# Moving three small loads of a graph attention kernel from SyncE to ScalarE, with the first piece of x ahead of them

## What was changed

SyncE's first instruction becomes the load of the first piece of x, and its second the next piece. The loads of transposed W, of the two columns of a and of W go to ScalarE, in that order, ahead of its table load. The semaphores and all that wait for them stay as they are.

```diff
         @blk.sync
         def _(sp):
-            sp.dma_start(WT_sb, WT).then_inc(a_loaded, 16)
-            sp.dma_start(a_sb[:, 0:2], a_cols).then_inc(a_loaded, 16)
...
             def load_x(q):
                 sp.dma_start(xT_all[:, q * XP:(q + 1) * XP], xT[q]).then_inc(xT_loaded[q], 16)
 
-            load_x(0)
-            sp.dma_start(W_sb[:], W).then_inc(w_loaded, 16)
-            for q in range(1, 8):
+            for q in range(0, 8):
                 load_x(q)
...
         @blk.scalar
         def _(act):
+            act.dma_start(WT_sb, WT).then_inc(a_loaded, 16)
+            act.dma_start(a_sb[:, 0:2], a_cols).then_inc(a_loaded, 16)
+            act.dma_start(W_sb[:], W).then_inc(w_loaded, 16)
             act.preload_act_table_set("natural_log_exp_and_others")
```

## The computation

```python
h = input @ W                                   # 8192x128 @ 128x128
a_src = a[:OUT, 0]
a_dst = a[OUT:, 0]
e = leaky_relu((h @ a_src)[:, None] + (h @ a_dst)[None, :], negative_slope=0.2)
valid = (adj > 0) & (h.sum(axis=1) != 0)[None, :]     # adj is 8192x8192 int32
att = softmax(where(valid, e, -1e9), axis=1)
att = where(valid, att, 0.0)
L = valid.sum(axis=1)
top = att.max(axis=1)
attention = where(att >= 1e-4, att, 0.0) * L[:, None]
attention = where((top > 1e-4)[:, None], attention, 0.0)
y = elu(h + attention @ h)
out = layernorm(x + y)
```

## The kernel as it stood

| | before |
|---|---|
| median of 3 runs | 207.24 us (207.09 to 207.38) |
| profiled execution | 207.52 us, span of its slowest core 205.6 us |
| spans of the eight cores | 203.1 to 205.6 us |
| busy of the span: PE, DVE, ACT | 82%, 85%, 86% |
| granted TensorE clock, mean of a core | 0.906 to 0.939 |

### One profiled run, no edit

One profiled execution on the slowest core, in us unless ns is written; L12 is line 12 of the kernel. 1 busy time (PEld: TensorE's weight loads), 2 busy tenths in 40 slices (PEclk: granted clock), 3 DMA queues, 4 the chain that ended last, 5 costly groups with the idle time before them and its releaser, 6 DMA issues.

```text
span 205.6 us, 4748 instructions; the slowest of 8 cores (203.1 to 205.6 us)
## 1 busy us (share of the span) xinstructions
PE 169.2 (82%) x1752; PEld 138.1 (67%) x1752; DVE 174.1 (85%) x406; ACT 176.2 (86%) x492; POOL 12.2 (6%) x29
## 2 busy tenths in 40 slices
PE   1587604939635999999999999999999999999970
PEld 0124403837435678889888878888878888888860
DVE  0289999999999999959999999999999645758864
ACT  2039999999999999959999999999999879999511
POOL 7000100000000000000000000000000000110513
PEclk9999965885965599999999999999999999999995
DMA  2999966866989984987566789583550000000010
GB/s 58 313 316 306 346 185 263 293 222 234 309 273 303 306 265 169 352 275 239 182 244 223 252 295 268 214 293 118 204 209 3 0 5 0 13 3 13 26 29 26
DMA packets 8550, 39.29 MB, mean 191 GB/s; under 512 B 976, under 2 KB 3408, under 8 KB 4432
## 3 DMA queue, kind: packets, MB, share of 16 engines
q1 hardware_dynamic: 8528, 39.00, 57.5%
HBM read 38.47 MB, written 0.52 MB: 190 GB/s over the span
## 4 chain that ended last, share of the span: by engine, by line
PE 69%; ACT 17%; DVE 5%; issue 3%; DMA 3%; SPq 0%; POOLq 0%; POOL 0%; DVEq 0%; ACTq 0%
PE acc L458 56%; ACT C L601 9%; ACT WBD L628 6%; PE stat L406 6%; PE acc L387 5%; DMA xT_all<-xT 3%; DVE C L825 2%; PE stat L466 1%; DVE T L812 1%; PE rows L437 1%; PE rows L374 1%; DVE tab L815 0%; DVE V L807 0%; PE acc L426 0%; POOLq L87 0%
## 5 line engine op out<-in xcount | busy, mean ns | idle before, releaser
L458 PE MATMUL acc<-WBD,T 128*128 128x256 bf16 x512 | 114.5, 275 | 0.0
L614 ACT ACTIVATE above<-rows,tab 128x256 fp8e4<-128x256 f32 x256 | 102.3, 795 | 1.6 <-PE rows L437 1.6
L458 PE MATMUL acc<-WBD,C 128*128 128x256 bf16 x256 | 58.3, 278 | 2.1 <-issue 2.1
L458 PE MATMUL acc<-WBD,xT_all 128*128 128x256 bf16 x256 | 56.3, 273 | 0.0
L458 PEld LDWEIGHTS acc<-WBD,T 128*128 128x128 fp8e5 x512 | 50.5, 99 | 5.9
L807 DVE TENSOR_SCALAR V<-adj 128x2048 uint8<-128x2048 int32 x32 | 39.1, 1231 | 0.0
L387 PE MATMUL acc<-W_sb,xT_all 128*128 128x128 f32 x128 | 23.4, 346 | 13.8 <-ACT WBD L628 13.8
L601 ACT ACTIVATE C<-rows,tab 128x512 fp8e4<-128x512 f32 x40 | 24.2, 813 | 11.7 <-PE rows L365 11.5
L387 PEld LDWEIGHTS acc<-W_sb,xT_all 128*128 128x128 f32 x128 | 20.7, 249 | 17.5 <-issue 16.3
L628 ACT ACTIVATE WBD<-acc,DB 128x128 f32<-128x128 f32 x104 | 30.3, 632 | 0.5 <-PE acc L387 0.5
L458 PEld LDWEIGHTS acc<-WBD,C 128*128 128x128 fp8e5 x256 | 25.4, 99 | 7.4 <-issue 4.2
(11 more groups left out here) (95 smaller groups left out, 144.0 us busy)
## 6 DMA issues: line engine op xcount, KB each, us to landing
adj<-adj SPq DMA_DIRECT2D x32, 1024.0 KB, 7.3
xT_all<-xT SPq DMA_DIRECT2D x8, 512.0 KB, 10.2
xN<-x SPq DMA_DIRECT2D x1, 512.0 KB, 12.4
out<-xN SPq DMA_DIRECT2D x8, 64.0 KB, 1.5
accS<-WT SPq DMA_DIRECT2D x1, 64.0 KB, 2.0
W_sb<-W SPq DMA_DIRECT2D x1, 64.0 KB, 5.6
id_sb<-ident SPq DMA_DIRECT2D x1, 64.0 KB, 13.2
a_sb<-a_cols SPq DMA_DIRECT2D x1, 1.0 KB, 3.3
```

The source lines that it names most:

```text
L458: last = nc.tensor.matmul(acc_of(j)[:, side * 2 * F:(side + 1) * 2 * F], masks[:, i, t * P:(t + 1) * P].bitcast(fp8e5), moving[:, c, side, :],
L614: last = nc.scalar.activation(by_chunk(above[:, k % NA], k)[:, i, :].bitcast(fp8), thr[n][:, 0:BLOCKS[n]], ACT.Relu, scale=-BIG, bias=tab[ ...
```

## Forecast, written ahead of the run

The prediction took the start to be bound by x's arrival, then busy DMA engines, ScalarE from 26 to 56 us, and TensorE to the end. It summed 207.24 - 0.90 + 0.2 = 206.5 us, range 205.8 to 207.4 us.

## Measured

New time over old: 1.0138, so slower.

The change makes the kernel slower. It takes 210.31 us (median, 209.65 to 210.38) where the kernel before took 207.17 us beside it; the medians lie 3.14 us apart, and the ratio estimated over all the runs is 1.0138, 95% interval 1.0106 to 1.017. The profiled execution took 209.65 us, the fastest of its four, with spans of 205.8 to 207.9 us. All ratios, and the time given for the experiment in which x is held back, leave out runs in which one die was disturbed.

A forecast was written before the change was run, and what follows sets the result against it.

The forecast's parts named there:

- The first piece of x is what the chain waits for, and is issued 0.90 us earlier.: Kernel head: x's arrival binds; its first piece is issued at 0.73 us instead of 1.63 us, removing 0.90 us.
- The product of W and a is done long before.: Kernel head: this product, started at 4.54 us, is done long before the first product with x at 7.56 us.
- The loads run side by side and may delay each other: Kernel head: loads running together may delay each other; with a possibly different granted clock, 0.2 us taken off the gain.
- The strongest way to the other side: Kernel head: columns of a land late beside x, first product with x after 7.56 us; 207.7 us, slower chance 0.12.
- A shift at the head is carried to the end.: Head to end: DMA stream, ScalarE (26 to 56 us), then TensorE pass on the 0.90 us gained at the head.

## Afterwards

### Why the prediction was wrong

**The main cause.** The two small loads that the first product needs, transposed W and the columns of a, went to a second queue while the long pieces of x were issued beside them from the start. Packets of the two queues were served in equal numbers, so each small load let about one long piece of x past. In the mean over the cores the transposed W landed 3.2 us later than before, and the columns of a, which came 0.8 us behind it before, now came 2.2 us behind it. The product with a started at 6.9 to 9.0 us instead of 3.1 to 4.5 us, everything behind it on the chain followed, and the kernel took 210.31 us instead of 207.17 us. What shows it: with all loads on SyncE and x still first it took 206.77 us (before, beside it: 207.31 us). With the changed kernel's own ScalarE loads but the later pieces of x held until the columns of a had landed, the product with a started at 4.9 to 5.8 us. With the three small loads on ScalarE and x issued only at 1.95 us, behind two short loads, it started at 3.0 to 4.3 us, so ScalarE's queue is not slow by itself. With W put ahead of the columns of a in ScalarE's queue, the kernel took 212.67 us.

**"The first piece of x is what the chain waits for, and is issued 0.90 us earlier."** Right. On four cores of the changed kernel its load took 3.8 to 4.2 us and on four 6.1 to 6.3 us, from 0.73 us on; before it was 4.2 to 6.0 us from 1.63 us on. It landed 1.0 us earlier in the mean, as forecast. Even so this was not used: on the slowest core it had landed by 7.0 us, and its product started at 10.12 us.

**"The product of W and a is done long before."** This is the step that failed. It was read from the kernel before, where the columns of a had landed before any long load was under way, and it was kept for a kernel where a long load is issued at the same moment. The reserve was thin as well: from the start of the product with a to the first product with x there are 1.25 us of product and copies (8.87 to 10.12 us), so of the 3.02 us between the two starts before only about 1.8 us were reserve, and 0.9 us of that was to be used up by the earlier x. The columns of a came 4.33 us later on the slowest cores.

**"The loads run side by side and may delay each other", +0.2 us.** The mechanism was named, but its size was off by more than ten times. Against the 0.90 us that was forecast as gain, the first product with x went 2.56 us the other way on the slowest cores, so the term was about 3.5 us at the head. It could have been bounded from the profile before: a piece of x is 512 KB, and at the 326 GB/s measured from 8 to 26 us that is 1.6 us. Two small loads stand ahead of the first product, so an estimate of one piece for each is 3.2 us. That is already beyond the reserve, and still below the 4.67 us measured in the mean. The strongest way to the other side, that the columns of a land late beside the packets of x, was the right one, but it was priced at 0.5 us, and the chance for slower was 0.12. Its condition was too strict as well: it asked for a delay of more than the 2.43 us of TensorE's idle time plus the gain, where the 1.8 us of reserve were enough.

**How the turns look.** The small loads landed one by one. In the changed kernel's slowest core the DMA issues read:

```profile
accS<-WT ACTq DMA_DIRECT2D x1, 64.0 KB, 6.3
W_sb<-W ACTq DMA_DIRECT2D x1, 64.0 KB, 10.0
...
a_sb<-a_cols ACTq DMA_DIRECT2D x1, 1.0 KB, 7.7
```

From issues at 0.72, 1.16 and 1.64 us these are landings at about 7.0, 8.8 and 11.6 us: 1.8 us from the first to the second, which is 1 KB, and 2.8 us to the third. Over the cores the step to the 1 KB load was 1.8 to 2.9 us (mean 2.2), and the step to W, 64 KB, 2.1 to 3.9 us (mean 2.8). In the kernel before, on one queue, the step to the 1 KB load was about 0.5 to 1.7 us. The profile's DMA part lists the second queue:

```profile
q10 hardware_dynamic: 432, 0.13, 0.4%
```

That is 432 packets for three loads. The kernel with W alone on ScalarE has 144 in this queue, the one with the transposed W and the columns of a has 288, so the 1 KB load has as many as a 64 KB load. The same part of the profile for the window from 3 to 9 us, in which both queues had work (q1 is SyncE's):

```profile
q1 hardware_dynamic: 400, 1.47, 85.9%
q10 hardware_dynamic: 388, 0.11, 11.6%
```

So packets of x, of 4 KB each, and packets of the small loads, of 512 or of 8 bytes, were served in about equal numbers. At 388 packets in 6 us the 144 packets of one small load take 2.2 us, which is the step measured for the 1 KB load. A piece of x is spread over 128 partitions too, so about one piece of x passes for each small load. How many packets an engine takes from one queue in a turn is not shown by these counts.

The Trainium skill, "DMA: Bandwidth & Descriptors", section "Queues, rings and completion order", says that each DMA engine goes round the queue rows that have work, one packet of several descriptors at a time. By that rule two queues with work advance together, and the trace agrees: 400 packets of one queue went with 388 of the other, and the columns of a came sooner (product at 4.9 to 5.8 us) when the other queue held only one piece of x. The Trainium skill says on the same page, section "Issuing engines are not separate DMA queues", that loads started by different engines share the same 16 DMA engines, and that a second issuer saves issue time alone. Here it saved 0.90 us of issue for x, but did more than that: the small loads landed later, and the ratio was 1.0138.

**"A shift at the head is carried to the end."** Right, in the other direction. The thresholds of the first block came 2.66 us later, the last main products 2.19 us, the span 2.3 us. The 0.5 us between came back on TensorE, with a granted clock of 0.75 and 0.72 in the 12 us after the thresholds, where it had been 0.50 and 0.52 (0.50 is the level of 1.2 GHz all the time). Across kernels too: with W ahead of the columns of a the first product with x was 5.0 us later than before in the mean, and the kernel 5.4 us slower. The changed kernel's 3.14 us are more than its mean shift of 2.42 us; its profiled run was the fastest of four, and the slowest of eight cores sets the time, whose landings differ by 2.1 us. How that spread falls in the runs without a trace stays open.

**Which part of the change costs.** Neither part alone costs this much. W alone on ScalarE had a ratio of 1.0024 (1.0 to 1.0048), the transposed W and the columns of a alone on ScalarE with x first 1.0040 (1.0016 to 1.0064), x first with one queue 0.9978 (0.9955 to 1.0001), and all together 1.0138. In the second of these W lay between the first and the second piece of x on SyncE, which most likely let the columns of a past sooner; with those two loads and W on ScalarE and only the later pieces of x held back it was 1.0074 (1.005 to 1.0098), and the product with a started 2.7 us earlier than with the whole change. So the full delay of that product needs long pieces of x that follow one another while the small loads wait.

### What to carry to other kernels

A load that the first instruction of a chain needs did well here ahead of the long loads, or behind exactly one of them in the same queue (206.77 us). In a second queue beside long loads its packets were served in equal numbers with theirs, and 1 KB over 128 partitions, which has as many packets as 64 KB, waited nearly as long. Before a long load is moved up, look at what else lands in the head of the kernel, take its reserve after the move and not before, and price the wait as at least one long load for each small load up to and with the one that is needed (here 2.2 to 2.8 us each, and 3.2 us for the first). Holding the long loads back with a wait gives the small ones free way, but here the DMA engines then stood idle and the later pieces paid for it.

### What was not expected of the hardware

- A load of 1 KB took nearly as long in its turn as one of 64 KB: 2.2 us in the mean behind the load ahead of it (1.8 to 2.9), against 2.8 us (2.1 to 3.9), with 144 packets each. Packets of 512 and of 8 bytes were served in about equal numbers with packets of 4 KB (388 to 400 from 3 to 9 us).
- Moving a load that was not even ahead of the waiting one, W, to the other queue moved the product with a by about 1.8 us in the mean (8.08 to 6.25 us): with W between two pieces of x on SyncE, four cores had the product with a at 5.31 to 5.51 us and four at 6.90 to 7.18 us.
- ScalarE's queue is as quick as SyncE's at the start: from it the columns of a let the product start at 3.04 to 4.32 us when x was held back to 1.95 us, against 3.13 to 4.54 us from SyncE.
